# Key and query stacks written from SBUF to SBUF, values kept on chip, and look-ahead maxima spread over projection and attention

### What is the reference?

```python
h = _sln(hidden, w, ln_g, ln_b, Wg, bg, Wb, bb)     # layer norm, scaled and shifted by the condition
qkv = (h @ Wqkv.T + bqkv).reshape(B, N, num_heads, hd, 3)
...
energy = jnp.einsum('bhqd,bhkd->bhqk', q, k)
att = jax.nn.softmax(energy, axis=-1) / D ** 0.5
out = jnp.einsum('bhqk,bhkd->bhqd', att, v)
...
out = out @ Wp.T + bp
h1 = out + hidden
h2 = _sln(h1, w, ln_g, ln_b, Wg, bg, Wb, bb)
return h2 + h1
```

### What was edited?

Queries and keys of groups 0 and 1 go straight from the SBUF tiles of high and low parts into the stacks; groups 2 and 3 still go through DRAM, item 3's stack is loaded in pieces by block. The columns of the weights are reordered on the host so that a tile's 128 partitions are (channel, head). Values stay in SBUF, written by ScalarE without their bias, which is added to the attention's output instead (`bvs`). The ones in the stacks come by DMA from a tensor in DRAM. The tiles of the projection are reordered, the input of the layer norm has four buffers, low parts of queries and keys are made from PSUM in one VectorE instruction, the low part of the rows on GpSimd. The look-ahead is one stream of slots: 128 of them in the projection, then three in each tile of attention. The sums of the probabilities, the split of the output and that of the last weight are shared out anew. Lines that are only removed are seen in the kernel above and mostly left out here.

```diff
+class Lookahead:
...
+    BANKS = 3
+    HEAD = 3
...
+        order = [(0, 0), (1, 0), (0, 1), (1, 1), (0, 2), (0, 3), (1, 2), (1, 3)] + [(item, b) for item in (2, 3) for b in range(KB)]
+        self.slots, self.turn_at, self.last_at = [], {}, {}
+        ended = None
+        for item, b in order:
+            for n in range(self.units):
+                if n == self.HEAD and ended is not None:
+                    self.add_turn(ended)
+                    ended = None
+                self.slots.append((item, b, n))
+            if b == KB - 1:
+                ended, self.last_at[item] = item, len(self.slots) - 1
+        self.add_turn(ended)
+    def add_turn(self, item):
+        self.turn_at[item] = len(self.slots)
+        self.slots.append((item, None, None))
...
+    def tensor(self, pe, a, b):
+        for at in range(a, b):
+            item, block, n = self.slots[at]
+            wait(pe, self.done, at - self.BANKS + 1)
+            if block is None:
+                wait(pe, self.all_max, item + 1)
+                pe.transpose(self.bank(at)[0:16, 0:P], self.m16[:], self.common.ident[:]).then_inc(self.mm, 1)
+                continue
+            if n == 0:
+                for sem, count in self.early.ready(item, block):
+                    pe.wait_ge(sem, count)
+            h, t = divmod(n, C)
+            kst, qst = self.early.kst[item % 3], self.early.qst[item % 3]
+            pe.matmul(self.bank(at), qst[0:96, h, t * P:(t + 1) * P], kst[0:96, h, block * D:(block + 1) * D],
...
+    def vector(self, dve, a, b):
+        for at in range(a, b):
+            item, block, n = self.slots[at]
+            p = item % 2
+            if block is None:
+                wait(dve, self.mm, at + 1)
+                wait(dve, self.negmax_loaded[p], 32 * (item // 2))
+                dve.tensor_copy(self.nmh[:, p], self.bank(at)[0:16, 0:P]).then_inc(self.half, 1)
+                wait(dve, self.half, item + 1)
+                dve.tensor_tensor(self.nml[:, p], self.bank(at)[0:16, 0:P], self.nmh[:, p].bitcast(F32), ALU.subtract).then_inc(self.done, 1)
+                continue
+            if block == 0 and n == 0:
+                wait(dve, self.all_max, item - 1)
+            wait(dve, self.mm, at + 1)
+            col = n * self.KB + block
+            dve.tensor_reduce(self.mx[:, p, col:col + 1], self.bank(at), AX.X, ALU.max).then_inc(self.done, 1)
...
+class Early:
...
+        self.qst = [mem.at(f"qst{n}", [98, 4, D], F32R, at[2 + n]) for n in range(3)]
+        self.mx = mem.at("mx", [P, 2, 64], F32, at[5])
+        self.back = [mem.sem(f"stack{n}_back") for n in range(2)]
+        self.qk_loaded = [[mem.sem(f"qk{n}_{b}_loaded") for b in range(KB)] for n in range(2, 4)]
+        self.ones_back = [mem.sem(f"ones{n}_back") for n in range(2)]
...
+    def ready(self, item, block):
+        if item < 2:
+            return [(self.back[item], 48 * (block + 2))]
+        return [(self.qk_loaded[item - 2][block], 96 if block == 0 else 48)]
...
+        GROUPS = [("q", 0), ("k", 0), ("v", 0), ("k", 1), ("v", 1), ("k", 2), ("k", 3), ("v", 2), ("v", 3)]
+        TILES = [(kind, b, n) for kind, b in GROUPS for n in range(C)]
...
+        STATS = {step: t for t, step in enumerate([0, 2, 4, 6, 9, 11, 13, 15, 16, 17, 18, 19])}
+        NORM = {step + 1: t for step, t in STATS.items()}
+        TURN = {step + 2: t for step, t in STATS.items()}
+        NORM_AT = {t: step for step, t in NORM.items()}
+        LOAD = {NORM_AT[t - RING] + 1: t for t in range(RING, LN_TILES)}
...
+        LOOKS = [0] * 8 + [4] * 20 + [6] * 8
+        LOOK_AT = [sum(LOOKS[:i]) for i in range(len(TILES) + 1)]
...
+        def slot_free(eng, i):
+            kind, b, g = TILES[i]
+            if kind == "q":
+                return
+            if g < 2:
+                eng.wait_ge(early.back[g], 48 * (b + 1))
+            else:
+                eng.wait_ge(f_stored[g - 2], 32 * (b + 1))
...
         def load(sp, t):
...
-            sp.dma_start(xw[:, t % 2], x2[(t + K) * P:(t + K + 1) * P, :]).then_inc(x_loaded[t % 2], 16)
+            wait(sp, xn_done, t - RING + 1)
+            sp.dma_start(xw[:, t % RING], x2[(t + K) * P:(t + K + 1) * P, :]).then_inc(x_loaded[t % RING], 16)
...
         def sync_first(sp):
...
+            for t in range(RING):
+                load(sp, t)
...
+            def store(i):
+                kind, b, g = TILES[i]
+                if kind == "v":
+                    return
+                wait(sp, fl_done, F_AT[i] + 1)
+                hi, lo = fh[:, g].bitcast(F32), fl[:, g].bitcast(F32)
+                if g < 2 and kind == "q":
+                    for row, part in enumerate((hi, lo, hi)):
+                        sp.dma_start(qst[g][HD * row:HD * row + HD].bitcast(F32), part).then_inc(early.back[g], 16)
+                elif g < 2:
+                    for row, part in enumerate((hi, hi, lo)):
+                        sp.dma_start(kst[g][HD * row:HD * row + HD, :, b * D:(b + 1) * D].bitcast(F32), part).then_inc(early.back[g], 16)
+                else:
+                    to, cols_ = (q_hl, slice(0, D)) if kind == "q" else (k_hl, slice(b * D, (b + 1) * D))
+                    for n, part in enumerate((hi, lo)):
+                        sp.dma_start(to[n, (g - 2) * P:(g - 1) * P, cols_], part).then_inc(f_stored[g - 2], 16)
+            for sem, count in before.more["stored"]:
+                sp.wait_ge(sem, count)
+            for g in range(2):
+                sp.dma_start(kst[g][3 * HD:3 * HD + 2].bitcast(F32).rearrange("o h t -> o (h t)"), ones_d).then_inc(early.ones_back[0], 16)
+            for i in range(len(TILES)):
+                if i in LOAD:
+                    load(sp, LOAD[i])
+                store(i)
+            looks.load_negmax(sp, 0)
...
+            def rest(t):
+                b, k = t // K + 1, t % K
+                to_h, to_l = (x_[:, :, k * P:(k + 1) * P] for x_ in rows[b % 2].parts)
+                wait(pool, hh_done, t + 1)
+                pool.tensor_tensor(to_l, hf[:, t % 2], to_h.bitcast(F32), ALU.subtract).then_inc(hl_done, 1)
...
+        def scalar(act):
+            def evacuate(i):
+                kind, b, n = TILES[i]
+                wait(act, p_mm, i + 1)
+                if kind == "v":
+                    kt = K * b + n
+                    act.activation(v[kt // 8][:, :, kt % 8, :], ps_p[:, i % PBANKS, :].rearrange("p (g f) -> p g f", g=C),
+                                   ACT.Copy).then_inc(v_done, 1)
+                else:
+                    slot_free(act, i)
+                    bias = COL["b_q1" if kind == "q" else "b_k1"] + n
+                    act.activation(fh[:, n], ps_p[:, i % PBANKS, :], ACT.Identity, bias=cols[:, bias:bias + 1]).then_inc(fh_done, 1)
...
+            def rest(i):
+                kind, b, n = TILES[i]
+                if kind == "v":
+                    return
+                bias = COL["b_q1" if kind == "q" else "b_k1"] + n
+                wait(dve, fh_done, F_AT[i] + 1)
+                dve.scalar_tensor_tensor(fl[:, n], ps_p[:, i % PBANKS, :], cols[:, bias:bias + 1], fh[:, n].bitcast(F32),
+                                         ALU.add, ALU.subtract).then_inc(fl_done, 1)
+            for i in range(len(TILES) + 1):
+                live_ = i < len(TILES)
+                if live_:
+                    looks.vector(dve, *looks_of(i, 0))
+                if i in STATS:
+                    stats(STATS[i])
+                if i > 0:
+                    rest(i - 1)
+                if live_:
+                    looks.vector(dve, *looks_of(i, 1))
+                    looks.vector(dve, *looks_of(i, 2))
+                if i in NORM:
+                    normalise(NORM[i])
+                if live_:
+                    looks.vector(dve, *looks_of(i, 3))
...
+            def project(i):
+                kind, b, n = TILES[i]
...
+                if i >= PBANKS:
+                    old = i - PBANKS
+                    if TILES[old][0] == "v":
+                        wait(pe, v_done, V_AT[old] + 1)
+                    else:
+                        wait(pe, fl_done, F_AT[old] + 1)
+                for c in range(C):
+                    at = slice(n * P, (n + 1) * P)
+                    if kind == "v":
+                        mm = triple(pe, ps_p[:, i % PBANKS, :], (hi[:, c, at], lo[:, c, at]), [x_[:, c, :] for x_ in w[2].parts],
+                                    c == 0, c == C - 1)
+                    else:
+                        mm = triple(pe, ps_p[:, i % PBANKS, :], [x_[:, c, at] for x_ in w["qk".index(kind)].parts],
+                                    (hi[:, c, :], lo[:, c, :]), c == 0, c == C - 1)
+                    if c == C - 1:
+                        mm.then_inc(p_mm, 1)
+                    looks.tensor(pe, *looks_of(i, c))
...
-    PE_SUMS = [(4, 7, 11, 15)] * END + [(15,)]
...
+    FIRST_LOOK, LOOKS = before.more["looked"], 3
```

(166 more changed lines are left out.)

614 lines of the change are left out of this document (198 added, 416 removed).

### What did one profiled run look like?

One profiled execution on the slowest core, in us unless ns is written; L12 is line 12 of the kernel. 1 busy time (PEld: TensorE's weight loads), 2 busy tenths in 40 slices (PEclk: granted clock), 3 DMA queues, 4 the chain that ended last, 5 costly groups with the idle time before them and its releaser, 6 DMA issues.

```text
span 1112.2 us, 13363 instructions; the slowest of 8 cores (1102.4 to 1112.2 us)
## 1 busy us (share of the span) xinstructions
PE 1010.2 (91%) x4989; PEld 732.0 (66%) x4989; DVE 690.0 (62%) x941; ACT 430.9 (39%) x1015; POOL 384.3 (35%) x229
## 2 busy tenths in 40 slices
PE   3779999999999999999999999796896999999888
PEld 2557677777877887887887888674674443545343
DVE  4787777787764534243334354664655678787987
ACT  2334334555553412211221222531430565655654
POOL 1553511112101222022022031303101798888873
PEclk9879999999999999999999999986997899999988
DMA  9803101312127201101101311876755907020101
GB/s 251 228 11 115 47 29 58 131 40 75 50 74 210 96 10 48 57 9 48 57 10 48 123 39 51 208 151 158 176 99 133 217 1 180 1 77 1 58 1 38
DMA packets 52828, 94.97 MB, mean 85 GB/s; under 512 B 4550, under 2 KB 13078, under 8 KB 51483
## 3 DMA queue, kind: packets, MB, share of 16 engines
q1 hardware_dynamic: 52524, 94.02, 31.1%
q10 hardware_dynamic: 240, 0.11, 0.1%
HBM read 69.92 MB, written 24.13 MB: 85 GB/s over the span
## 4 chain that ended last, share of the span: by engine, by line
PE 72%; DVE 11%; DMA 8%; SPq 4%; issue 2%; ACT 2%; POOL 0%; DVEq 0%; POOLq 0%; ACTq 0%
PE psum L72 16%; PE psum L74 16%; PE psum L73 16%; PE psum L1663 5%; PE psum L1689 4%; PE psum L1651 4%; DMA k_hl<-qkv_fl 4%; DMA all_kst<-k_hl 3%; DVE l_acc L1606 2%; DVE win_pr L580 2%; PE psum L721 2%; SPq L312 1%; PE psum L699 1%; PE psum L672 1%; PE psum L686 1%
## 5 line engine op out<-in xcount | busy, mean ns | idle before, releaser
L1540 ACT ACTIVATE l_prob<-psum 128x512 f32<-128x512 f32 x256 | 134.9, 602 | 126.3 <-PE psum L1663 119.9
L1517 POOL TENSOR_TENSOR l_acc<-l_acc,l_prob 128x2048 f32<-128x2048 f32 x33 | 155.2, 4703 | 28.5 <-ACT l_prob L1540 25.2
L923 DVE CAST ff_gh<-ff_g 128x512 fp32r<-128x512 f32 x64 | 34.8, 543 | 173.4 <-ACT ff_g L887 170.9
L1558 DVE TENSOR_REDUCE all_mx<-psum 128x1 f32<-128x512 f32 x192 | 119.6, 681 | 35.9 <-PE psum L1651 35.7
L887 ACT ACTIVATE ff_g<-psum,l_cols 128x512 f32<-128x512 f32 x64 | 44.1, 690 | 246.9 <-PE psum L74 246.8
L72 PE MATMUL psum<-win_wqkv_hi,win_hl 128*128 128x512 f32 x192 | 80.8, 421 | 11.0 <-DVE win_hl L541 9.3
L72 PE MATMUL psum<-l_rows_hi,l_w_lo 128*128 128x512 f32 x208 | 82.1, 395 | 0.0
L1663 PE MATMUL psum<-all_qst,all_kst 98*128 98x512 f32 x192 | 77.9, 443 | 4.5 <-ACT l_prob L1540 4.5
L74 PE MATMUL psum<-l_rows_hi,l_w_hi 128*128 128x512 f32 x208 | 81.3, 391 | 0.0
L73 PE MATMUL psum<-l_rows_lo,l_w_hi 128*128 128x512 f32 x208 | 81.1, 390 | 0.0
L73 PE MATMUL psum<-win_wqkv_lo,win_hh 128*128 128x512 f32 x192 | 77.4, 403 | 0.0
(11 more groups left out here) (232 smaller groups left out, 2393.4 us busy)
## 6 DMA issues: line engine op xcount, KB each, us to landing
all_kst<-k_hl SPq DMA_DIRECT2D x24, 256.0 KB, 7.4
ff_w_raw<-in_w_ff SPq DMA_DIRECT2D x5, 1024.0 KB, 16.6
win_xw<-in_x SPq DMA_DIRECT2D x16, 256.0 KB, 3.1
win_xres<-in_x SPq DMA_DIRECT2D x16, 256.0 KB, 2.8
x<-win_xo SPq DMA_DIRECT2D x16, 256.0 KB, 2.0
ff_xw<-x SPq DMA_DIRECT2D x16, 256.0 KB, 2.6
ff_xres<-x SPq DMA_DIRECT2D x16, 256.0 KB, 4.6
x<-ff_xo SPq DMA_DIRECT2D x16, 256.0 KB, 2.0
```

Source lines behind the costliest of these rows:

```text
L1517: pool.tensor_tensor(a, first, prob[:, kt % RING], ALU.add).then_inc(pool_done, 1)
L1540: act.activation(prob[:, kt % RING, h], ps_st[:, BANK[HG * kt + h], :], ACT.Exp).then_inc(exp_done, 1)
L1558: dve.tensor_reduce(mx[:, n:n + 1], ps_mx[:, BANK[n], :], AX.X, ALU.max).then_inc(max_done, 1)
```

### How long did it take before?

| what | before |
|---|---|
| median of 3 runs | 1118.6 us |
| profiled execution, slowest core | 1112.2 us |
| TensorE busy in the span | 1010.2 us (91%) |
| VectorE busy | 690.0 us (62%) |
| ScalarE busy | 430.9 us (39%) |
| GpSimd busy | 384.3 us (35%) |
| GpSimd additions of probabilities (L1517) | 33 of 4703 ns |
| moved by DMA | 94.97 MB |

### Faster or slower?

Faster: a run takes 3.9% less time than it did.

The changed kernel takes 1073.2 us (median); the kernel before, on the same chip, 1116.63 us. The ratio is 0.961, 95% interval 0.957 to 0.965: 43 us, or 3.9%, faster. The profiled execution has 1071.8 us against 1112.2 us.

A forecast was written before the change was run, and what follows sets the result against it. TensorE was taken to bound the kernel, with holes, from the projection's start to the end. Savings of 16 us in the projection and 22 us in attention made 38 us off: 1080 us predicted, range 1058 to 1100 us.

The forecast's parts named there:

- the projection: From first evacuation to first values product: TensorE work 133 us, VectorE nearly level, 147 us instead of 163, 16 us saved.
- attention: From first values product to output stage: fewer look-ahead matmuls, more sums on TensorE, 207 us instead of 229, 22 us saved.
- this step: Projection: key stacks lose their second hop through DRAM, which causes nearly all of 26.5 us of look-ahead waits.
- The 163 us: Length read from the last chain for the projection, from the first evacuation to the first values product, before the change.
- VectorE as the bound of the projection: Projection: VectorE over 5 us a tile against TensorE's 3.5; projection 190 us, time 1130 us; slower by over 1%: 0.03.
- the pitch of a tile: Attention: values products without sums between them stand 2.81 us apart with three extra matmuls; 64 such tiles are 180 us.
- The last item profits most: Attention's last item: gains most, as the weight split and most of VectorE's additions leave it; no separate size given.
- Spreading the look-ahead: Projection gets 64 more look-ahead matmuls at 0.22 us; attention falls from 192 to 128, three a tile instead of up to five.

The follow-up runs named there:

- 72 slots: The changed kernel with 72 slots of look-ahead in the projection instead of 128, the rest in attention: 1094.4 us; rearranged with the maxima in time, 1078.3 us.

### Why was the prediction right, and where it was not?

The forecast was 1080 us, 38 us faster, with 1058 to 1100 us as its range; measured were 1073.2 us, 43 us faster. The time is closer than the two stages in it: the projection gained 25 us where 16 us were forecast, attention 18 us where 22 us were, and the two errors partly cancel.

**Main cause.** The key and query stacks of two groups are written straight from SBUF, one transfer in place of two, and TensorE no longer stands still for them in the projection. With this alone put into the kernel before, it took 1090.8 us (ratio 0.980, 22 us faster); with the trip through DRAM put back alone in the changed kernel, it took 1113.3 us (ratio 1.000), so without it the change gains nothing. The prediction named this step and expected 16 us from it and the rest of the projection's changes. Measured are 25 us: from its first evacuation to the first values product the projection takes 174.1 us before and 149.5 us after, with 64 look-ahead matmuls more in it. TensorE's waits for key stacks fall from 26.2 us to 1.3 us. The rest of the gain is in attention (18 us), mostly by 64 look-ahead matmuls fewer, and the direct writes made the room for them: the projection is as long with them (149.5 us) as it was in the kernel before with direct writes alone (149.1 us).

**Why it weighs 22 us in one kernel and 40 us in the other.** TensorE's program is in order, and the look-ahead of a block is an obstacle in front of all the projection behind it. With two transfers in a row, the changed kernel stands still for 35.2 us in four waits, the longest 19.4 us; the kernel before for 26.2 us, the longest 8.2 us. In the kernel before with direct writes other waits grow by 9 us, for a normalised row tile and for a maximum, and take part of the gain back.

The granted clock adds to it. Over the projection it was 0.86 in the kernel before (37 us idle), 0.92 with the direct writes alone (19 us idle), 0.96 after the change (11 us idle) and 0.87 with the trip put back (42 us idle). The same 576 matmuls took 142.4 us of busy time with the trip put back and 132.3 us after the change: 10 of the 40 us are the clock. The kernel before shows it at one wait, which ends at 768 us (bounds, length, busy time and number on TensorE, its weight loads, VectorE, ScalarE, GpSimd, then the granted clock, DMA share, GB/s):

```profile
768.00:772.00 4.00, 4.00 (x10) 3.02 (x11) 1.38 (x2) 0.00 (x0) 2.12 (x1) 0.50 0.83 288
776.00:780.00 4.00, 4.00 (x19) 3.26 (x18) 3.45 (x7) 0.00 (x0) 0.00 (x0) 1.00 0.01 1
```

Right behind the wait TensorE runs at 1.2 GHz (0.50) and does 10 matmuls in 4 us, where it does 19 at 2.4 GHz (1.00). The prediction priced the waits and left out what the clock costs behind them. By the Trainium skill, "TensorE: Matmul & The Clock Gate", section "What's actually happening", the clock is throttled by default and activity releases it; the trace here agrees, with 0.50 right behind an 8 us wait and 1.00 once TensorE had worked again.

**A single hop is no quicker than before.** A transfer into the key stacks lands in 7.4 us (median) from DRAM in the kernel before, in 8.3 us straight from SBUF in the same kernel with the direct writes; in the changed kernel it is 5.3 us from DRAM and 7.4 us from SBUF. What is saved is one of two transfers in a row, with its semaphore and its issue, not the speed of a transfer. The views of the stacks have, for these four in this order:

```profile
DMA to landing us min/median/max: 4.4/7.4/13.0
DMA to landing us min/median/max: 4.2/8.3/12.3
DMA to landing us min/median/max: 4.0/5.3/9.3
DMA to landing us min/median/max: 4.3/7.4/11.0
```

**The start of the projection.** The prediction took a piece of the chain at 703.6 us for the first evacuation of the projection. It was not: the first one starts at 692.7 us in the kernel before. The 163 us from which it subtracted were a stretch of the stage; the whole is 174 us. What it took off the stretch, 16 us, was 9 us too little for the stage.

**VectorE as the bound of the projection.** This was the strongest way to the other side, at 1130 us. It did not come: TensorE's waits for a maximum are 1.4 us in all, and VectorE is busy for 107 of 143 us. The wait that the prediction did not see is another one: the query stack's transfer (12.8 us) holds its source buffer, ScalarE waits 10.8 us for it with the first key tile, VectorE stands behind ScalarE, and TensorE stands 8.5 us for a row tile.

**Attention.** Forecast 207 us, measured 211 us (229 before). The step that was too small is the pitch of a tile: 2.81 us, read where three output matmuls ride along, against 2.90 us with three of look-ahead; 44 tiles have look-ahead, and 44 times 0.09 us is 4 us. "The last item profits most" was wrong: by the starts of their values products the four items lose 4.5, 3.5, 6.2 and 4.0 us, so the third profits most. With VectorE's work in the last item as before, attention was 3 us longer in the profile and the kernel took 1074.4 us, with an interval that overlaps the change's own. TensorE does not bound every tile either: with nothing beside the scores and values a tile takes 2.67 us and the chain goes through ScalarE's exps; three look-ahead matmuls make it 2.90 us, 0.08 us each. A fourth costs 0.2 us more (3.13 us with 72 slots in the projection), and with five a tile took 3.30 us in the kernel before and 3.70 us with 72 slots.

**Spreading the look-ahead** was taken for a shift of equal work from attention to projection, and that holds roughly. With 56 fewer look-ahead matmuls in the projection and the maxima in time the kernel took 1078.3 us: the projection was 9.5 us shorter and attention 16 us longer. So the spread makes use of the room that the direct writes left, and by itself it is worth about 5 us.

**Values on chip.** Storing the values to DRAM as well and loading the first ones back took the changed kernel to 1079.4 us, 7 us more. TensorE waited 6.1 us for the negated maxima, whose load stood behind the stores in one engine's program, and not for the values. In the kernel before the wait for the values is 1.8 us. So what the trip was worth in the change is not shown.

**What stays open.** From the direct writes alone (1090.8 us) to the whole change (1072.8 us) are 18 us. The look-ahead's place is about 5 of them. The other 13 us lie between the direct writes alone and the changed kernel with 72 slots of look-ahead in the projection: 9 us in the projection (149.1 to 140.0 us), 4 us in attention (231 to 227 us). They fall to the order of the tiles, the four input buffers, the values on chip, the evacuation by one ScalarE instruction, the sums and the reciprocals in PSUM, which no run separated.

### What carries over to other kernels?

Count the transfers in a row between a tile and the first instruction that needs it, and compare their landing times with the distance in TensorE's own program; taking one out is worth the wait and the clock behind it (31 and 10 us here). Judge each placing of look-ahead work by when its result is needed as well as by its amount: the same 56 matmuls cost 22 us where the maxima came late and VectorE's splits stood among them, and 5 us where neither was so. Spread them evenly: the first three in a tile of attention cost 0.08 us each here, every further one 0.2 us or more. Take a stage's bounds from its first instruction in a view of its tile, not from the first line that a chain happens to show.

### What did the runs show of the hardware?

- One and the same product on VectorE, 128x512 elements, took 3557 ns in the middle with both inputs in SBUF, and 677 ns with the reciprocal left in PSUM. GpSimd was adding up probabilities beside the two long ones before, and beside the first two of the three after (from 902.9 to 912.1 us beside the one at 908.5 us). First the kernel before, then after (one line's view: number, minimum/median/maximum, first and last start):

```profile
L1585 DVE TENSOR_TENSOR l_o<-l_o,l_rec x3: 1747/3557/3567, 936.4 to 1061.2; 128x512 f32<-128x512 f32 x3
L1562 DVE TENSOR_TENSOR l_o<-l_o,psum x3: 676/677/680, 908.5 to 1015.2; 128x512 f32<-128x512 f32 x3
```

  The Trainium skill, "SBUF — State Buffer", section "Who interferes with whom", says that such a product with both inputs in SBUF contends with GpSimd's reads; the two lines agree.
- The first transfers from SBUF into the query stack take 12.8 us, in a stretch (700 to 720 us) in which DMA is 97% busy. Over the whole projection, one of high parts into the key stacks lands in 6.3 us in the middle.
